# The middle norm of the attention layers, worked in two pairs of batches

**Profiler page.** How to read it: one execution, slowest core, us unless ns; L and a number is a source line. 1 busy time by engine, 2 the same in 40 slices (tenths; PEclk the granted TensorE clock), 3 DMA queues, 4 the chain that set the end, 5 groups by cost and what they waited for, 6 DMA issues and landing times. The chain is left out here.

```text
span 2000.4 us, 24599 instructions
## 1 busy us (share of the span) xinstructions
PE 1744.4 (87%) x8743; PEld 1103.4 (55%) x8743; DVE 1491.3 (75%) x2453; ACT 1316.4 (66%) x2110; POOL 632.6 (32%) x761
## 2 busy tenths in 40 slices
PE   8999788889888979999677887999787678888998
PEld 5888565657565656888323333787232333333786
DVE  6887677877787766878876773687788777773787
ACT  6999586667767778999545666555653445666554
POOL 1444210111101111444525433132698425423131
PEclk9999999999999998999878988999899879998999
DMA  3222000000000001221000000110355000000210
GB/s 104 76 69 66 19 19 1 19 19 19 1 19 19 11 11 49 74 79 48 17 1 1 1 1 1 59 58 0 113 163 176 1 1 1 1 1 1 68 49 21
DMA packets 35081, 73.12 MB, mean 37 GB/s; under 512 B 3600, under 2 KB 8080, under 8 KB 34960
## 3 DMA queue, kind: packets, MB, share of 16 engines
q1 hardware_dynamic: 34960, 71.56, 11.1%
HBM read 70.03 MB, written 1.51 MB: 36 GB/s over the span
## 5 line engine op out<-in xcount | busy, mean ns | idle before, releaser
L673 DVE TENSOR_TENSOR hid_lo<-arena,hid_hi 128x512 fp32r<-128x512 f32 x384 | 343.2, 906 | 71.5 <-ACT arena L619 70.0
L1762 DVE TENSOR_REDUCE arena<-ps 128x1 f32<-128x512 f32 (+3 forms) x352 | 216.4, 640 | 60.3 <-PE ps L1385 54.5
L1553 ACT ACTIVATE arena<-ps 128x1024 f32<-128x1024 f32 (+3 forms) x256 | 167.9, 702 | 106.7 <-PE ps L1400 106.0
L557 PE MATMUL ps<-x_hi,w_hi 128*128 128x512 f32 x512 | 209.1, 408 | 1.9 <-DVE arena L788 1.9
L558 PE MATMUL ps<-x_lo,w_hi 128*128 128x512 f32 x512 | 203.7, 398 | 0.0
L559 PE MATMUL ps<-x_hi,w_lo 128*128 128x512 f32 x512 | 203.7, 398 | 0.0
L616 ACT ACTIVATE hid_hi<-ps,wslot 128x512 fp32r<-128x512 f32 x256 | 177.1, 692 | 34.2 <-PE ps L559 6.4
L1381 PE MATMUL ps<-arena 128*128 128x512 bf16 (+3 forms) x512 | 137.5, 330 | 54.6 <-DVE arena L1762 23.1
L1668 POOL TENSOR_SCALAR_AFFINE_SELECT arena<-arena 128x256 f32<-128x256 f32 x256 | 109.8, 435 | 228.9 <-ACT arena L1553 225.9
L619 ACT ACTIVATE arena<-ps,wslot 128x512 f32<-128x512 f32 x256 | 175.1, 684 | 0.0
L640 POOL TENSOR_TENSOR x<-x,arena 128x512 f32<-128x512 f32 x64 | 108.2, 1694 | 147.3 <-DVE arena L631 147.3
(11 more groups left out here) (333 smaller groups left out, 4146.2 us busy)
## 6 DMA issues: line engine op xcount, KB each, us to landing
arena<-gates_dram SPq DMA_DIRECT2D x96, 256.0 KB, 3.4
arena<-bc_dram SPq DMA_DIRECT2D x79, 256.0 KB, 3.4
wslot<-pack_a SPq DMA_DIRECT2D x16, 514.5 KB, 3.4
wslot<-pack_b SPq DMA_DIRECT2D x8, 900.5 KB, 4.5
wslot<-pack_c SPq DMA_DIRECT2D x8, 768.0 KB, 4.2
res<-x_in SPq DMA_DIRECT2D x4, 256.0 KB, 4.9
out_dram<-res SPq DMA_DIRECT2D x4, 256.0 KB, 2.9
con<-consts_dram SPq DMA_DIRECT2D x1, 575.0 KB, 3.9
```

Of the source, the lines that this page charges most:

```text
L557: pe.matmul(ps[:, bank, :], w1, hi, start=start, stop=False)
L673: dve.tensor_tensor(hid_lo[item % 2][:, k, :], hid32[:, k, :], hid_hi[item % 2][:, k, :].bitcast(F32), ALU.subtract).then_inc(S["hid_ok"], 1)
L1553: act.activation(pt[:, u % NPT, :, 0:n], ps[:, 2 * r:2 * r + 2, 0:n], ACT.Exp, scale=SCALE).then_inc(S["exp_ok"], 1)
L1762: dve.tensor_reduce(neg_max[:, i, heads[0]:heads[-1] + 1:step], ps[:, bank, 0:len(heads) * keys].rearrange("p (m k) -> p m k", k=keys), AX ...
```

**Timings so far.**

| | value |
|---|---|
| time, median of 3 runs | 2001.83 us (1997.03 to 2002.9) |
| time of the profiled execution | 2002.2 us |
| its span | 2000.4 us |
| TensorE matmul busy | 1744.4 us (87%) |
| VectorE busy | 1491.3 us (75%) |
| ScalarE busy | 1316.4 us (66%) |
| GpSimd busy | 632.6 us (32%) |

**Reference program.**

```python
def layer(h, p):
    ...
    att = jnp.einsum('bshd,bhdm,bsh->bshm', q, kv, z).reshape(b, s, d)
    h = h + att @ wo + bo_
    h = _ln(h, g1_, be1_)
    y = jax.nn.gelu(h @ w1 + c1_, approximate=False) @ w2 + c2_
    return (_ln(h + y, g2_, be2_), None)
```

**Modification.** The variances of batches 0 and 1 go to bank 4, those of batches 2 and 3 to bank 7, and each pair has a logarithm and an exponential of its own, on 64 partitions. The broadcasts of the first pair come before the variance of batch 3, those of the second pair between the first `ff1` matmuls. ScalarE does the first pair's root before it squares batch 3, loads the gelu's table after the second pair's root, and alternates `gelu` and `mid_high`. VectorE's order follows.

```diff
@@ -819,6 +819,7 @@
 
 
         LN2_BANK = [3, 1, 2, 3]
+        MID_BANKS = [4, 7]
         CUTS = [(B_WQ, B_WO), (B_W2, B_KVB)]
 
         def pe_layers(pe, c):
@@ -922,19 +923,28 @@
 
                 def mid_var(b):
                     pe.wait_ge(S["mid_sq"], m + b + 1)
-                    pe.matmul(ps[32 * b:32 * b + 32, 4, :], mean_w[:, 0:32], sq[:, b, :], start=True, stop=True,
+                    pe.matmul(ps[32 * b:32 * b + 32, MID_BANKS[b // 2], :], mean_w[:, 0:32], sq[:, b, :], start=True, stop=True,
                               skip_group_check=True).then_inc(S["mid_var"], 1)
 
-                for b in range(NB):
+                def outputs(b):
                     pe.wait_ge(S["qz_ok"], m + b + 1)
                     pe.matmul(ps[:, b, :], kv_bd[:, b, :], qf[:, b, :], start=False,
                               stop=True).then_inc(S["o_mm"], 1)
-                for b in range(NB):
-                    mid_var(b)
-                pe.wait_ge(S["root_ok"], 2 * l + 2)
-                for b in range(NB):
+
+                def root_rows(b):
+                    pe.wait_ge(S["root_ok"], m + 2 * (b // 2) + 2)
                     pe.matmul(ps[:, 4 + b, :], ccol("pick")[32 * b:32 * b + 32], root[32 * b:32 * b + 32, :],
                               start=True, stop=True).then_inc(S["root_bc"], 1)
+
+                for b in range(3):
+                    outputs(b)
+                mid_var(0)
+                mid_var(1)
+                outputs(3)
+                mid_var(2)
+                root_rows(0)
+                root_rows(1)
+                mid_var(3)
 
                 def ff1(b, k):
                     n = FC * b + k
@@ -960,6 +970,9 @@
                     for k in range(FC):
                         if item < NB:
                             ff1(item, k)
+                        if (item, k) == (0, 1):
+                            root_rows(2)
+                            root_rows(3)
                         if item:
                             ff2(item - 1, k)
                         if item == 2 and k == 1:
@@ -1032,14 +1045,18 @@
                     act.activation(kv_bd[:, b, :], ps[:, b, 384:384 + P], ACT.Copy).then_inc(S["g_ok"], 1)
                 if l == 0:
                     act.wait_ge(S["cb_ok"], 1)
-                for b in range(NB):
+
+                def mid_square(b):
                     act.wait_ge(S["o_mm"], m + b + 1)
                     act.activation(sq[:, b, :], ps[:, b, :], ACT.Square, bias=c_bias[:, l:l + 1]).then_inc(S["mid_sq"], 1)
-                act.wait_ge(S["mid_var"], m + 4)
-                act.activation(root, ps[:, 4, :], ACT.Ln, bias=eps).then_inc(S["root_ok"], 1)
-                act.wait_ge(S["root_ok"], 2 * l + 1)
-                act.activation(root, root, ACT.Exp, scale=-0.5).then_inc(S["root_ok"], 1)
-                act.preload_act_table_set("gelu_and_others")
+
+                def mid_root(pair):
+                    half = slice(64 * pair, 64 * pair + 64)
+                    act.wait_ge(S["mid_var"], m + 2 * pair + 2)
+                    act.activation(root[half], ps[half, MID_BANKS[pair], :], ACT.Ln,
+                                   bias=eps[half]).then_inc(S["root_ok"], 1)
+                    act.wait_ge(S["root_ok"], m + 2 * pair + 1)
+                    act.activation(root[half], root[half], ACT.Exp, scale=-0.5).then_inc(S["root_ok"], 1)
 
                 def mid_high(b):
                     act.wait_ge(S["by_ok"], 2 * m + b + 1)
@@ -1063,13 +1080,19 @@
                     act.activation(sq[:, b, :], ps[:, 4 + b, :], ACT.Square,
                                    bias=c_bias[:, LAYERS + l:LAYERS + l + 1]).then_inc(S["bsq_ok"], 1)
 
+                for b in range(3):
+                    mid_square(b)
+                mid_root(0)
+                mid_square(3)
                 mid_high(0)
+                mid_root(1)
+                act.preload_act_table_set("gelu_and_others")
+                gelu(0, 0)
                 mid_high(1)
-                gelu(0, 0)
+                gelu(0, 1)
                 mid_high(2)
+                gelu(0, 2)
                 mid_high(3)
-                gelu(0, 1)
-                gelu(0, 2)
                 gelu(0, 3)
                 for b in range(1, NB):
                     for k in range(FC):
@@ -1196,10 +1219,11 @@
                     dve.tensor_tensor(mid_lo[:, b, :], sq[:, b, :], mid_hi[:, b, :].bitcast(F32),
                                       ALU.subtract).then_inc(S["mid_lo_ok"], 1)
 
-                for b in range(NB):
+                def mid_biased(b):
                     dve.wait_ge(S["mid_sq"], m + b + 1)
                     dve.tensor_scalar(rstd[:, b, :], ps[:, b, :], c_bias[:, l:l + 1], None,
                                       ALU.add).then_inc(S["mid_xc"], 1)
+
                 def mid_scaled(b):
                     dve.wait_ge(S["mid_xc"], m + b + 1)
                     dve.wait_ge(S["root_bc"], m + b + 1)
@@ -1219,15 +1243,18 @@
                 def mid_shifted(b):
                     shifted(2 * m, b, sq, w[:, B_G1:B_G1 + 1], w[:, B_BE1:B_BE1 + 1], S["mid_ok"])
 
+                for b in range(3):
+                    mid_biased(b)
                 mid_scaled(0)
+                mid_shifted(0)
+                mid_biased(3)
+                mid_low(0)
                 mid_scaled(1)
-                mid_shifted(0)
-                mid_low(0)
+                mid_shifted(1)
                 mid_scaled(2)
-                mid_shifted(1)
+                mid_shifted(2)
                 mid_low(1)
                 mid_scaled(3)
-                mid_shifted(2)
                 mid_shifted(3)
                 mid_low(2)
                 mid_low(3)
```

**Forecast.** The prediction took the feed-forward matmuls to bound the kernel, starting from the first correction tile. That tile 1.4 us later in each of eight layers made 11 us, hence 2013 us, range 1999 to 2026.

**Outcome.** The edit cost 1.2% of the run time.

The changed kernel takes 2031.59 us (median of 6 runs, 2021.4 to 2035.35); the kernel before took 2006.09 us beside it (6 runs, 1997.03 to 2022.34). The ratio is 1.0121, with a 95% interval of 1.0091 to 1.0151: about 24 us slower. The profiled execution of the changed kernel has a span of 2033.1 us.

What follows compares the result with a forecast made beforehand.

Steps and rivals of the forecast that it cites:

- What bounds the layer: In each layer the feed-forward matmuls bound the kernel: TensorE runs without a gap once its first correction tile is ready.
- The lead of the first pair is spent on ScalarE: The first high part's 1.7 us lead is spent on ScalarE, where the 1.28 us table load follows the second root.
- The low parts hold VectorE: VectorE's program has all four low parts ahead of the first correction tile, so it begins at 326.7, not 325.20.
- The other outcome that was named: The 1.7 us lead reaches the dense matmuls; eight layers give back 14 us, 1988 us; faster by over 0.3%: chance 0.15.
- The size of the lateness: The first correction tile on VectorE comes 1.5 us later per layer, taken as 1.4 us to allow for overlap.
- The clock: On the slow side, TensorE's new gap of nearly 3 us may bring a half-clock stretch, some 10 us more.
- The sum: Over eight layers, 1.4 us of lateness per layer makes 11 us, for a forecast of 2013 us.

**Why the prediction was wrong.**

The main cause of the measured outcome is a late tile, and a slow clock behind it. VectorE takes up the first correction of the gelu 17.92 us after the attention's scaling instead of 15.94, in each of eight layers. The gap of 2.5 us that TensorE then has is followed by a half-clock stretch in six of them. What ends last ahead of the tile is ScalarE's new order, a gelu and a high part by turns: it makes the fourth high part of the middle norm late, and VectorE, whose program has all four low parts ahead of the first correction, waits for it.

With the new ScalarE order alone, in the kernel before and without pairs, the tile came after 18.08 us and the kernel took 2023.01 us, 1.0082 times the kernel before (1.0056 to 1.0108). With the pairs kept and ScalarE's old order put back, the tile came after 16.99 us and the kernel took 2010.21 us, 1.0018 times (1.0001 to 1.0035). So ScalarE's order is enough to make the tile as late as it was, and most of the lost time goes with it (by the lengths of the layer, 65.67 us against 67.15 and 64.19, half of it). The 1.05 us that stay have a second cause: VectorE waits 1.22 us for the broadcast of the second pair's root. That is read from the timeline, and no run removed it. With the last two low parts moved behind the first corrections, and nothing else changed, the kernel took 2003.05 us, 0.9985 times (0.9969 to 1.0002). This move takes away the wait for the fourth high part and also 1.2 us of low parts from in front of the tile.

Point by point:

- **What bounds the layer** (the dense matmuls, from the first correction tile on): right. In every variant the layer is the time to that tile plus 48 us, or up to 50.6 us where the clock fell.
- **The lead of the first pair is spent on ScalarE**: right as a mechanism. The first high part came 1.16 us sooner (forecast: 1.7), and the first gelu started at the same point as before, 12.11 us after the scaling of the second layer in both, with the table load now behind the second root.
- **The low parts hold VectorE**: right. VectorE waits 0.66 us for the fourth high part directly ahead of the last low part and the tile. The other outcome that was named, 1988 us because the low parts would not hold VectorE, did not come even with the last two moved behind the first corrections (2003.05 us). VectorE then still waited for the second pair's broadcast and began the product of batch 2 12.83 us after the scaling, where the kernel before has 11.44. The prediction had no term for this wait. It did not decide the changed kernel's time, as ScalarE's path ended 0.66 us behind VectorE's.
- **The size of the lateness**: wrong, and the first step that failed. The sum had 1.5 us and took 1.4 "for overlap"; it was 1.98 us, 4.6 us more in eight layers. The term that was too small is the way from the first pair's root to the first high part. The root ended where it was forecast (320.38 in the second layer; forecast 320.31, if the 5.01 us are added by which that layer ran later than in the kernel before). From there 1.98 us were taken over from the kernel before, where TensorE sits idle when the root is ready and starts the broadcast at once. Now the variance matmuls of batch 2 stand in front of it in TensorE's program; they start at 319.95, the broadcast at 320.92, 0.54 us after the root, and the way takes 2.50 us (this is read from the order of the rows; no run took it apart). There was no overlap to allow for: the remaining ScalarE steps took 8.60 us from the first high part's start to the fourth's end, forecast 8.7.
- **The clock**: wrong, the second step and the larger error. "A stretch at half clock, some 10 us more" stood in the range and not in the sum, as if it were a chance. It came behind the gap in 6 of 8 layers, at about 1.5 us each and once 2.7 us, on the way from the correction tile to the next layer's scaling, which takes 47.95 us at full clock. With the gap filled by matmuls of no use the kernel took 2018.13 us where the changed kernel took 2031.59, by their ratios to the kernel before 0.66% less, about 13 us (10 us by the layers' lengths).
- **The sum**: 11 us forecast; 8 x 1.98 = 15.8 us for the late tile and 8 x 0.98 = 7.8 us for what lies behind it, nearly all of it clock, make 23.7 us, and the ratio gives 24 us (18 to 30 by its interval). The absolute time lies some 4 us higher still, as the kernel before took 2006.09 us in six runs and not the 2001.83 us of the three from which the forecast started.

The Trainium skill, page "TensorE: Matmul & The Clock Gate", section "HAM oscillation — how this bites in real kernels", tells of a matmul loop in which the wait for data between groups makes each next group start at half clock, so that the transition is paid every time. This case agrees in part: 0.50 was granted behind the gap in 6 of 8 layers and not in the other two, in the second layer the first matmuls behind it still ran at full clock (0.39 to 0.51 us each), and with the gap filled it was 1.00 in all eight.

What stays open: how much of the lost time the late broadcast of the second pair costs. With the pairs kept and ScalarE's old order, the layer was 1.48 us longer than before, which would be 12 us in eight layers, but the ratio of 1.0018 gives only 0 to 7 us. Another order of those broadcasts was not tried, and neither were the moved low parts in the kernel before.

**What to carry to other kernels.**

When work is split to start earlier, follow the first item of the bounding engine back through every program order, not only through the data: here a tile that depended on batch 0 alone waited for batch 3, since it stood behind it in VectorE's program. A table load that was hidden in a wait becomes a cost when the split fills the wait, here 1.28 us on ScalarE's path. A new gap ahead of dense matmuls should be counted with a stretch at half clock behind it, as a term of the sum: here six of eight gaps of about 2.5 us had one, and with the gaps cut to 0.5 to 0.8 us by the moved low parts none had.

**What was not expected of the hardware.**

A broadcast of 32 partitions that finds TensorE busy with a variance matmul of 32 columns started 0.54 us after its input was ready, where it took 0.05 us on an idle TensorE (317.03 to 317.08 in the kernel before).

ScalarE's table load took 1.28 us, and both edges were tight: it started 0.01 us after the exponential ended (325.07), and the gelu started 0.02 us after the load ended. The Trainium skill, page "ScalarE: Activation LUTs", section "What ACT_TABLE_LOAD costs", has about 1283 ns for the load, which agrees, and about 1380 ns of drain with it, which this trace does not show: from the end of the exponential to the start of the gelu there are 1.31 us in all.

The half-clock stretches are not the same in each layer, though the layers' programs are: in the changed kernel two of the eight had none, with the same gap of about 2.5 us in front.
